# A wait for the landing of the chunk ahead, put among GpSimd's indirect gathers

**Trace summary.** How to read it: one execution, slowest core, us unless ns; L and a number is a source line. 1 busy time by engine, 2 the same in 40 slices (tenths; PEclk the granted TensorE clock), 3 DMA queues, 4 the chain that set the end, 5 groups by cost and what they waited for, 6 DMA issues and landing times.

```text
span 493.7 us, 8914 instructions
## 1 busy us (share of the span) xinstructions
PE 444.2 (90%) x3412; PEld 424.3 (86%) x3412; DVE 279.7 (57%) x572; ACT 119.6 (24%) x236; POOL 335.6 (68%) x324
## 2 busy tenths in 40 slices
PE   0588428999999999999999999999999999999987
PEld 0487328999998999899999999899999999899876
DVE  2398224885367835584567825783567626781350
ACT  1346100032212222133113321222113321232213
POOL 5788777777777777777777777777777777720000
PEclk9989959899999999999999999999999999999999
DMA  7999792335222541235223543343222522400000
GB/s 138 248 247 179 191 132 56 70 86 106 68 72 73 93 88 51 76 87 110 53 69 69 102 81 56 85 79 103 53 69 75 108 71 69 74 23 1 0 1 0
DMA packets 35561, 42.16 MB, mean 85 GB/s; under 512 B 15476, under 2 KB 28412, under 8 KB 35544
## 3 DMA queue, kind: packets, MB, share of 16 engines
q1 hardware_dynamic: 23208, 20.77, 22.4%
q0 software_dynamic: 10240, 20.99, 16.7%
q10 hardware_dynamic: 2096, 0.17, 0.4%
HBM read 41.90 MB, written 0.01 MB: 85 GB/s over the span
## 4 chain that ended last, share of the span: by engine, by line
PE 82%; POOL 9%; DMA 3%; issue 3%; DVE 2%; ACT 1%; ACTq 0%; POOLq 0%; DVEq 0%
PE sel_ps L283 33%; PE gram_ps L302 24%; PE work_ps L327 10%; POOL gathered L243 9%; PE work_ps L265 6%; PE work_ps L335 5%; DMA gathered<-table,tile_ids 2%; DVE pairs L608 2%; PE work_ps L310 1%; PE work_ps L318 1%; ACT rows_T L455 1%; PE work_ps L397 1%; PE work_ps L406 1%; DMA tile_ids<-ids 0%; ACT x L463 0%
## 5 line engine op out<-in xcount | busy, mean ns | idle before, releaser
L243 POOL DMA_INDIRECT gathered<-table,tile_ids x320 | 335.4, 1048 | 100.5 <-issue 93.9
L283 PE MATMUL sel_ps<-onehot,table_hi 125*128 125x256 f32 x768 | 193.4, 291 | 24.1 <-DVE table_lo L629 17.7
L283 PE MATMUL sel_ps<-onehot,table_lo 125*128 125x256 f32 x768 | 189.2, 286 | 0.0
L598 DVE TENSOR_SCALAR onehot<-id_rows,row_no 128x512 fp32r<-128x512 int32 x384 | 160.4, 484 | 40.5 <-DMA id_rows<-ids_selected 19.7
L608 DVE STREAM_TRANSPOSE pairs<-gram_ps 32x512 f32<-32x512 f32 x128 | 91.2, 713 | 147.2 <-PE gram_ps L302 145.9
L283 PEld LDWEIGHTS sel_ps<-onehot,table_hi 125*128 125x128 f32 x768 | 149.5, 195 | 25.2 <-DVE table_lo L629 17.7
L283 PEld LDWEIGHTS sel_ps<-onehot,table_lo 125*128 125x128 f32 x768 | 149.7, 195 | 0.0
L302 PEld LDWEIGHTS gram_ps<-rows_T 128*128 128x128 f32 x1024 | 120.9, 196 | 7.9 <-issue 5.5
L302 PE MATMUL gram_ps<-rows_T 128*128 128x128 f32 x1024 | 123.2, 280 | 4.1 <-DVE pairs L608 4.1
L446 ACT ACTIVATE rows_T<-work_ps 128x512 f32<-128x512 f32 x80 | 46.5, 595 | 94.1 <-PE work_ps L265 94.1
L265 PE MATMUL work_ps<-ident,gathered 128*128 128x128 f32 x320 | 48.7, 276 | 17.7 <-DMA gathered<-table,tile_ids 14.7
(11 more groups left out here) (24 smaller groups left out, 93.0 us busy)
## 6 DMA issues: line engine op xcount, KB each, us to landing
id_rows<-ids_selected SPq DMA_DIRECT2D x48, 256.0 KB, 4.9
gathered<-table,tile_ids POOLq DMA_INDIRECT x320, 2.7
pairs<-tables_selected SPq DMA_DIRECT2D x6, 448.0 KB
x<-tables_selected SPq DMA_DIRECT2D x6, 448.0 KB
w_sb<-w SPq DMA_DIRECT2D x1, 1024.0 KB, 5.9
w_sb<-w SPq DMA_DIRECT2D x1, 512.0 KB, 6.8
pairs<-tables_selected SPq DMA_DIRECT2D x6, 52.0 KB
x<-tables_selected SPq DMA_DIRECT2D x6, 52.0 KB
```

The costliest lines, as they stand in the source:

```text
L243: nc.gpsimd.indirect_dma_start(gathered[:, t, g, :], None, tables_gathered[g], bass.IndirectOffsetOnAxis(ap=slot_id, axis=0)).then_inc(chu ...
L283: last_op = nc.tensor.matmul(sel_ps[:, u % 2, e, :], part[0:SEL_P, 2 * u + e, k, :], onehot[0:SEL_P, h, kk, e, :], start=(e == 0 and k == ...
L598: last_op = nc.vector.tensor_scalar(onehot[:, h, kk, :, :].rearrange("p e s -> p (e s)"), id_rows[:, slot, :, :].rearrange("p e s -> p (e ...
```

**Starting point.**

| what | value |
|---|---|
| time, median of 3 runs (lowest to highest) | 495.48 us (490.15 to 495.55) |
| the profiled execution: its time / its span | 495.48 us / 493.7 us |
| mean granted TensorE clock | 0.979 |
| busy: TensorE matmul / weight load | 444.2 us (90%) / 424.3 us (86%) |
| busy: GpSimd / VectorE / ScalarE | 335.6 us (68%) / 279.7 us (57%) / 119.6 us (24%) |
| chain that ended last: TensorE / GpSimd / DMA | 82% / 9% / 3% |
| gathers: 320 indirect DMAs, mean of one on GpSimd | 1048 ns |

**Task.**

```python
def reference(dense_ctx, ids, tbl_0, ..., tbl_31, W_top1, b_top1, W_top2, b_top2, W_top3):
    e = jnp.stack([tbl_0[ids[:, 0]], ..., tbl_31[ids[:, 31]]], axis=1)       # 2048 x 32 x 128
    dot_products = jnp.einsum('bfd,bgd->bfg', e, e)
    iu, ju = jnp.triu_indices(32, k=1)
    z = dot_products[:, iu, ju]                                              # 2048 x 496
    h = jnp.concatenate([z, dense_ctx], axis=1)                              # 2048 x 512
    h = jnp.maximum(h @ W_top1 + b_top1, 0.0)                                # 512 -> 512
    h = jnp.maximum(h @ W_top2 + b_top2, 0.0)                                # 512 -> 256
    return h @ W_top3                                                        # 256 -> 1
```

**Change tried.** In the loop that issues the gathers, right after the first gather of a chunk, GpSimd now waits until all gathers of the chunk ahead of it have landed, and only then issues its second gather. This holds from the second chunk of the second pair on, for 69 of the 80 chunks. `CHUNKS[bc][1]` is four, the number of gathers in a chunk, and each landing adds 16 to the chunk's semaphore.

```diff
                         for g in range(first, first + n):
                             slot_id = tile_ids[:, 2 * p + t, g:g + 1]
                             nc.gpsimd.indirect_dma_start(
                                 gathered[:, t, g, :], None, tables_gathered[g],
                                 bass.IndirectOffsetOnAxis(ap=slot_id, axis=0)).then_inc(chunk_in[t][c], 16)
+                            if g == first and NC * (2 * p + t) + c > 2 * NC:
+
+                                bt, bc = divmod((NC * t + c - 1) % (2 * NC), NC)
+                                pool.wait_ge(chunk_in[bt][bc], 16 * CHUNKS[bc][1] * (p + 1 if t or c else p))
+                                pool.nop(nofuse=True)
```

**Outcome.** New time over old: 1.1344, so slower.

The changed kernel takes 561.43 us (median of 12 runs, 555.96 to 565.74) against 495.42 us for the kernel before in the same comparison. The ratio is 1.1344, with a 95% interval of 1.1291 to 1.1397; it is that of the mean times, without one run of the changed kernel in a slower state (565.74 us). The profiled execution has a span of 560.4 us and a mean granted clock of 0.957.

A forecast was written before the change was run, and what follows sets the result against it. The prediction took TensorE to bound the kernel where the change acts. 69 chunks losing 0.62 us make 43 us on GpSimd, less 25 us of lead leaves about 18; 495.5 + 18 gives 513 us, range 493 to 542 us.

The forecast's parts named there:

- The loss per chunk: In GpSimd's gather loop, each of 69 chunks was to lose about 0.62 us, 43 us in all.
- the lead is taken off the loss: GpSimd's gathers ahead of TensorE: about 25 us of the 43 us lost would not move the end, leaving about 18 us.
- 0.30 us from release to the next start: On GpSimd after each wait: the next gather was to start about 0.3 us after the landing released it.
- cold start: On GpSimd, the 0.86 us between the first gather's release and the next start was called perhaps a cold start.
- 0.1 us for late landings: At GpSimd's waits: gathers landing late beside the id loads were estimated to add 0.1 us per chunk on average.
- the median landing of 2.7 us: At each wait, the last gather of a chunk was taken to land 2.7 us after its start.
- The two steps of 2.48 us: On GpSimd, the next chunk's second gather would start undisturbed 2.48 us after the last gather's start, so waits hold at least 0.2 us.
- The alternative in the prediction: On GpSimd, 0.86 us after each release: 1.1 us lost per chunk, 76 us in all, time near 545 us; no separate chance given.
- its likeliest case: With 0.3 us after each release on GpSimd, TensorE waits about 18 us in the later pairs, giving 513 us.

**Why the prediction was wrong.**

The prediction was 513 us, 493 to 542; 561 us came. The direction and the mechanism were right: GpSimd, which issues the gathers, loses time at every chunk of four, the lead that its gathers have over TensorE takes up a part, and the rest moves the end. The loss per chunk was too small by half, 0.62 us in place of 1.29.

- **Main cause of the outcome.** GpSimd issues gathers without a break before the change, one each 1.25 us, and is ahead of TensorE (taken over all gathers from the second pair of tiles on, one each 1.33 us). With the change it stops at 69 chunks until the chunk ahead has landed, and each stop costs 1.29 us on average: the last gather starts at 524.3 us, not 435.2. That uses up the lead of 24.7 us, and TensorE's last transpose starts 64.4 us later. With the same waits for the chunk two ahead, whose landing is over when it is asked for, the kernel took 489.6 us beside 489.3 us of the kernel before. So the cost is in waiting for a landing just ahead, not in the wait as an instruction. The 1.29 us have two parts, the restart after a landing and landings that come late.
- **That the lead is taken off the loss: right.** The prediction took 25 us off; the traces show 24.7. With the waits in the last two pairs of tiles only, 19 of 69, the gathers lost 25.8 us and the kernel 7.2 us, where a proportional share of the whole slowdown would be 18 us.
- **The step that failed first: 0.30 us from release to the next start.** The prediction took for it the gap between two gathers that wait for nothing. The trace after shows 0.76 us from the landing to the next start at 65 of the 69 waits, 1.05 at one and 2.73 at three. The kernel before held the nearer row: after its one real release, that of the first gather, 0.86 us passed. The prediction saw this row and set it aside as a cold start. The 0.46 us that were missing are 32 us over 69 chunks. Why a restart takes longer than a gap stays open.
- **The second: 0.1 us for late landings.** The prediction took the median landing of 2.7 us plus 0.1, an estimate with no row behind it. In the trace after, the landings that were waited for took 3.15 us on average: 33 of 69 under 2.7 us, and 24 over 3, these 4.2 us on average. Such landings are in the trace before too (27 of 70 over 3 us), but a median doesn't show a tail, and every tail landing stops the queue. The two steps of 2.48 us that the prediction set against the landing err a little the other way: at 1.33 us a gather they are 2.66. Put together, 3.15 + 0.76 - 2.66 is 1.25 us a chunk, near the 1.29 measured. With id loads of 32 KB in place of 256 KB (which leave out the new ids of 112 of the 128 partitions), the changed kernel took 522.8 us and its gathers lost 50.8 us; 4 of 70 landings were over 3 us. So of the 89.1 us about 51 are the restart after an ordinary landing, some 6 of them at the three long restarts, and about 38 are late landings. Counted from the first wait on, the late landings are about 35 us, since the two traces differ a little already ahead of it.
- **The alternative in the prediction,** a loss of 1.1 us per chunk with 545 us, was closer than its likeliest case: it had the restart nearly right and lacked the tail. The range ended just below it.
- **A wait is cheap where there is work ahead of it.** With the wait after the second gather in place of the first, 1.25 us later, the gathers lost 22.8 us and the kernel 4.3 us (493.5 against 489.3; ratio 1.0087, 1.0021 to 1.0153).

What the Trainium skill says of landings fits in part. Its page "DMA: Bandwidth & Descriptors", section "Anatomy of one DMA — SWDGE (gpsimd) path", gives a DMA from GpSimd a fixed cost of about 2.0 us, most of it completion, and adds that a semaphore wait happens on the issuing sequencer ahead of dispatch. The 2.44 to 2.45 us of an undisturbed 64 KB gather are 0.3 us above the 2.15 us that the section's formula gives as an estimate. The trace has the wait ahead of the gather too: the instruction behind the wait starts 0.03 us after the landing, and the gather 0.74 us after that. The same page, section "Issuing engines are not separate DMA queues", says that DMAs issued by different engines run on the same 16 DMA engines and interleave. The small id loads bear that out: the longest of the waits that a landing ended fell from 4.0 to 1.4 us.

**What to carry to other kernels.**

Before a wait is put into a queue that runs freely, ask how much work stands between the transfer and the wait, and hold against it the landing plus the restart, by a row where that engine was really released, not by the gap between instructions that waited for nothing. Take landings by their mean and tail, with what else moves data at the time: one late landing in three cost about 38 us here, beside about 51 for the restarts. Then take off the lead that the engine has over its consumer; a loss within the lead is free, and all beyond it moves the end.

**What the runs showed of the hardware that was not expected.**

GpSimd takes 0.72 us of "issue" from a released wait to the start of its next gather, where gathers in a row have a gap of 0.30 us, and 68 waits that are met leave that gap as it is. Three waits of the changed kernel show 2.69 us of "issue" after the release; one is this, in its chain (start us, us, what):

```profile
186.32 2.52 DMA gathered<-table,tile_ids
188.84 0.02 issue
188.86 0.02 POOLq L250
188.88 2.69 issue
191.57 0.77 POOL gathered L243
```

The three come at the 114th, 194th and 274th of the 320 gathers, 80 apart. With the small id loads it is the same three, and with the waits in the last two pairs the 274th, the only one of them behind a wait there. So the 2 us more go with a place in the program and not with the other traffic; in the kernel before, which never stops there, no gap between gathers is over 0.31 us. What they are is open.

TensorE's granted clock fell after its last wait. The windows of the end of the kernel after, then the like of the kernel before (window in us: its length, busy time of PE, PEld, DVE, ACT and POOL with counts, granted clock, DMA share, GB/s):

```profile
515.00:527.90 12.90, 9.16 (x61) 8.51 (x62) 5.50 (x10) 2.03 (x4) 6.60 (x7) 0.91 0.16 42
527.90:533.70 5.80, 5.80 (x19) 4.71 (x18) 0.00 (x0) 0.60 (x1) 0.00 (x0) 0.61 0.00 0
533.70:560.30 26.60, 21.67 (x180) 19.39 (x179) 6.66 (x11) 6.86 (x21) 0.00 (x0) 1.00 0.00 1
```

```profile
455.00:463.40 8.40, 7.62 (x56) 7.05 (x55) 3.77 (x6) 1.72 (x4) 0.00 (x0) 1.00 0.01 2
463.40:467.00 3.60, 3.60 (x20) 3.19 (x19) 2.15 (x5) 0.60 (x1) 0.00 (x0) 1.00 0.00 0
```

Right after the last transpose the granted clock is 0.61 on average, so that the engine is for much of this stretch at the lower of its two levels (1.2 of 2.4 GHz), and the sixteen products there take about 5.8 us, not 3.6. Before it fell, TensorE had been busy 9.16 of 12.90 us. The other runs show the same: in the stretch right after the last transposes the clock was 0.69 with the small id loads and 0.55 with the waits in the last two pairs, where TensorE had been busy 4.90 and 4.79 of the 8.40 us ahead of it, and 1.00 in the kernel before, with the waits for the chunk two ahead and with the wait after the second gather, at 7.62 of 8.40 us each. In the changed kernel this is 2.2 us at the end, in which TensorE is the path again; it brings the 64.4 us of the last transpose to the 66.7 us between the two spans.
